# One-core attention and mixture-of-experts block: smaller routing batches, one more shared group behind the routed tiles, more read-back buffers, fewer register loads

## The diff under test

Routing works in eight batches of two token tiles, and GpSimd's scatters, gate products and subtractions are placed in other turns. The last-but-one batch is routed in turn 20 and its ranks computed there. Two shared groups (`NCA = 2`) run before the routed tiles and two behind them, one after the other. The read-back of results has 12 buffers in place of 4. In the routed tiles TensorE loads one list of ten registers per eight tiles in place of two lists of eight, and works the second offset out of it.

```diff
-NCA = 3
+NCA = 2
-RBM = 4
-BATCHES = [(0, 4), (4, 4), (8, 2), (10, 2), (12, 2), (14, 2)]
+RBM = 2
+NB = 12
+BATCHES = [(n, RBM) for n in range(0, NT, RBM)]
...
-        yc = w_f[:, 0:4 * TOPK * D].rearrange("p (s n) -> p s n", s=4)
+        yc = w_f[:, 0:NB * TOPK * D].rearrange("p (s n) -> p s n", s=NB)
...
-            return routed(b) + (2 if BATCHES[b][1] == RBM else 1)
+            return routed(b) + 1
...
-            for t in range(4):
+            for t in range(NB):
                 sp.dma_start(yc[:, t, :], y_dram[...]).then_inc(s_yl[t], 16)
...
-            early = {13: 3, 14: 3, 15: 3, 17: 4, 18: 4, 19: 4, 20: 6, 21: 5}
-            late = {12: 2, 13: 2, 14: 2, 15: 1, 16: 3, 17: 2, 18: 2, 19: 2}
-            gated = {7: (0, 1), 8: (2, 3), 9: (4, 5), 10: (6, 7)}
-            lows = {9: 0, 10: 1, 11: 2}
+            early = {10: 2, 11: 2, 12: 3, 13: 2, 14: 3, 15: 2, 16: 3, 17: 2, 18: 3, 19: 2, 20: 6, 21: 6}
+            late = {9: 2, 10: 2, 11: 2, 12: 1, 13: 2, 14: 1, 15: 2, 16: 1, 17: 2, 18: 1, 19: 2}
+            gated = {7: (0, 1), 8: (2, 3), 9: (4, 5), 10: (6,), 11: (7,)}
+            lows = {8: 0, 9: 1, 12: 2}
...
-            some(TOPK * (NT - 3) - done[0])
+            some(TOPK * (NT - 2) - done[0])
             choices(len(BATCHES) - 1)
             some(TOPK * NT - done[0])
...
 # VectorE behind the turns
             route_scores(b)
             route_groups(b)
-            add_shared(0, 0)
             route_top(b)
             route_weights(b)
             act_(2)
+            route_places(b)
             low(2)
+            tile_table()
+            add_shared(0, 0)
+            act_(3)
+            table_rows()
+            low(3)
             add_shared(0, 1)
-            route_places(b)
-            act_(3)
-            tile_table()
-            low(3)
             add_shared(1, 0)
-            act_(4)
-            table_rows()
-            low(4)
             add_shared(1, 1)
-            act_(5)
-            low(5)
-            add_shared(2, 0)
-            add_shared(2, 1)
...
 # VectorE behind the routed tiles
-            for nn in (6, 7):
-                act_(nn)
-                low(nn)
-                add_routed(2 * (nn - 6))
-                add_routed(2 * (nn - 6) + 1)
-            for t in range(4, TPC * NCA):
-                add_routed(t)
-            add_shared(3, 0)
-            add_shared(3, 1)
-            dve.wait_ge(s_fin, 2 * NC)
-            for t in range(TPC * NCA, NT):
-                add_routed(t)
+            for ci in range(NCA, NC):
+                for i in range(2):
+                    act_(2 * ci + i)
+                    low(2 * ci + i)
+                    add_routed(4 * (ci - NCA) + 2 * i)
+                    add_routed(4 * (ci - NCA) + 2 * i + 1)
+                add_shared(ci, 0)
+                add_shared(ci, 1)
+            for ci in range(NCA, NC):
+                dve.wait_ge(s_fin, 2 * ci + 2)
+                for t in range(TPC * ci, TPC * (ci + 1)):
+                    add_routed(t)
...
 # TensorE in front of the routed tiles
             gate_up(3)
-            finish(0, 1)
             ranks(len(BATCHES) - 1, True)
-            down(2)
...
-            gate_up(4)
+            down(2)
+            pe.wait_ge(s_tab, 1)
+            tr(banks[BK_C][0:4, 2 * P:3 * P], tab[:], ident).then_inc(s_tabt, 1)
+            finish(0, 1)
             down(3)
             finish(1, 0)
-            pe.wait_ge(s_tab, 1)
-            tr(banks[BK_C][0:4, 2 * P:3 * P], tab[:], ident).then_inc(s_tabt, 1)
-            gate_up(5)
             finish(1, 1)
-            down(4)
-            down(5)
...
-            offs = [registers(mybir.EngineType.PE, 1, 1, Tile(0, 0), (NE - 1) * GU),
-                    registers(mybir.EngineType.PE, 2, 3, Tile(0, 0), (NE - 1) * D)]
-            finish(2, 0)
-            finish(2, 1)
+            offs = [registers(mybir.EngineType.PE, 2, 3, Tile(0, 0), (NE - 1) * D, UN + 2)]
...
-                    if t.d % UN == 0 and j != 0:
-                        offs[0] = registers(mybir.EngineType.PE, 1, 1, t, (NE - 1) * GU)
-                        offs[1] = registers(mybir.EngineType.PE, 2, 3, t, (NE - 1) * D)
+                if t.d % UN == 0 and j != 0:
+                    offs[0] = registers(mybir.EngineType.PE, 2, 3, t, (NE - 1) * D, UN + 2)
+                downs, ups = offs[0][t.d % UN], offs[0][t.d % UN + 2]
...
-                                  w_f[:, bass.ds(offs[0][t.d % UN] + (2 * GU + 2 * F * k), 2 * F)], ...)
+                                  w_f[:, bass.ds(ups * 2 + (2 * GU + 2 * F * k), 2 * F)], ...)
...
 # TensorE behind the routed tiles
-            gate_up(6)
-            gate_up(7)
-            down(6)
-            down(7)
-            finish(3, 0)
-            finish(3, 1)
+            for ci in range(NCA, NC):
+                gate_up(2 * ci)
+                gate_up(2 * ci + 1)
+                down(2 * ci)
+                down(2 * ci + 1)
+                finish(ci, 0)
+                finish(ci, 1)
```

More of the change, by code:

```diff
@@ L289, in build @@
         s_fys = [sem(f"tile_stored{i}") for i in range(4)]
-        s_yl = [sem(f"results_loaded{i}") for i in range(4)]
+        s_yl = [sem(f"results_loaded{i}") for i in range(NB)]
         s_c1 = sem("results_halved")
@@ L383, in shifts, with registers @@
             return 32 * (n // 3 + 1) - (16 if n % 3 == 0 else 0)
-        def registers(engine, row, lag, t, top):
+        def registers(engine, row, lag, t, top, count=UN):
             return nc.values_load_multi_w_load_instructions(
-                reg_row[row:row + 1, lag, bass.ds(t.times(1), UN)], [engine], min_val=0, max_val=top,
+                reg_row[row:row + 1, lag, bass.ds(t.times(1), count)], [engine], min_val=0, max_val=top,
                 skip_runtime_bounds_check_because="the table of tiles holds no greater value")[1]
@@ L467, in _ @@
                 sp.dma_start(out[P * t:P * (t + 1), :], x_all[:, t, :]).then_inc(s_out, 16)
-                if t + 4 < NT:
-                    n = t + 4
-                    sp.dma_start(yc[:, t % 4, :], y_dram[TOPK * P * n:TOPK * P * (n + 1), :].rearrange("(p k) d -> p (k d)", k=TOPK)).then_inc(s_yl[t % 4], 16)
+                if t + NB < NT:
+                    n = t + NB
+                    sp.dma_start(yc[:, t % NB, :], y_dram[TOPK * P * n:TOPK * P * (n + 1), :].rearrange("(p k) d -> p (k d)", k=TOPK)).then_inc(s_yl[t % NB], 16)
             sp.wait_ge(s_out, 16 * NT)
@@ L513, in body @@
                         g.tensor_scalar(nm[:, i, 1:2], mv[:, 1, n6 % 2, 0:1], pw_out[:, i, 2:3], -1.0, ALU.mult, ALU.mult).then_inc(s_nm2, 1)
-                some(min(early.get(j, 0), 2))
-                for b in range(len(BATCHES) - 1):
+                some(min(early.get(j, 0), 1))
+                for b in range(len(BATCHES) - 2):
                     if j == chosen(b) + 1:
                         choices(b)
-                some(max(early.get(j, 0) - 2, 0))
+                some(max(early.get(j, 0) - 1, 0))
                 for i in gated.get(j, ()):
@@ L544, in body @@
                 some(late.get(j, 0))
+                if j == NT + 4:
+                    choices(len(BATCHES) - 2)
             def low(n):
@@ L891, in body @@
                 for b in range(len(BATCHES) - 1):
-                    if j == routed(b) + 1:
+                    if j == chosen(b):
                         route_groups(b)
-                    if j == chosen(b) and BATCHES[b][1] == RBM:
-                        route_weights(b)
+                if j == NT + 4:
+                    route_top(len(BATCHES) - 2)
+                    route_weights(len(BATCHES) - 2)
                 if j == NT + 4:
@@ L919, in body @@
                         route_scores(b)
-                    if j == routed(b) + 1:
+                    if j == chosen(b) and b < len(BATCHES) - 2:
                         route_top(b)
-                        if BATCHES[b][1] < RBM:
-                            route_weights(b)
+                        route_weights(b)
                 if j == NT + 4:
+                    route_places(len(BATCHES) - 2)
                     low(1)
@@ L978, in add_routed @@
             def add_routed(t):
-                y_ = yc[:, t % 4, :]
-                dve.wait_ge(s_yl[t % 4], 16 * (t // 4) + 16)
+                y_ = yc[:, t % NB, :]
+                dve.wait_ge(s_yl[t % NB], 16 * (t // NB) + 16)
                 v.tensor_tensor(y_[:, 0:2 * D], y_[:, 0:2 * D], y_[:, 2 * D:4 * D], ALU.add).then_inc(s_c1, 1)
@@ L1153, in _ @@
             ffn_rows(1)
[L1154 to L1158, removed]
             def tiles(t, j):
@@ L1177, in _ @@
             ftiles(act, tiles)
[L1178 to L1181, removed]
+            for ci in range(NCA, NC):
+                for nn in (2 * ci, 2 * ci + 1):
+                    silu(nn)
+                    high(nn)
+                ffn_rows(ci)
         @block.tensor
@@ L1313, in half_up @@
                     pe.wait_ge(s_wlo, 3)
```

(18 more changed lines are left out.)

## The program it belongs to

```python
def _route(hidden, gate_weight, bias):
    scores = jax.nn.sigmoid(hidden @ gate_weight.T)           # 16 experts in 4 groups
    scores_for_choice = scores + bias[None, :]
    grp = scores_for_choice.reshape(T, N_GROUP, epg)
    group_scores = jax.lax.top_k(grp, 2)[0].sum(-1)
    group_idx = jax.lax.top_k(group_scores, TOPK_GROUP)[1]    # 2 of 4 groups
    ...
    topk_idx = jax.lax.top_k(masked, TOP_K)[1]                # 4 of 16 experts
    return (jnp.take_along_axis(scores, topk_idx, axis=1), topk_idx)
...
g = jnp.einsum('th,nfh->ntf', hidden, gate_w)                 # 128 wide per expert
u = jnp.einsum('th,nfh->ntf', hidden, up_w)
act = jax.nn.silu(g) * u
routed = jnp.einsum('ntf,nhf,tn->th', act, down_w, weight_matrix)
out = routed + _swiglu(hidden, sh_gate_w, sh_up_w, sh_down_w) # shared expert, 256 wide
...
x = x + gb * out
```

## Baseline

| what | before |
|---|---|
| median of 3 runs | 450.8 us |
| the profiled execution: its own time / its span | 451.23 us / 449.4 us |
| busy: TensorE / VectorE / ScalarE / GpSimd | 365.7 / 265.0 / 227.7 / 237.5 us |
| chain that ended last: TensorE / VectorE / issue / ScalarE / GpSimd / DMA | 61 / 12 / 8 / 8 / 5 / 4 % |
| 64 row scatters (L567) on GpSimd | 63.6 us, 994 ns each |
| 60 to 260 us: granted clock, DMA share | 0.94, 0.23 |
| 290 to 380 us: granted clock | 1.00 |
| 410 to 420 us: TensorE busy, granted clock, DMA share | 5.44 us, 0.98, 0.70 |
| 420 to 430 us: TensorE busy, granted clock, DMA share | 4.04 us, 0.50, 0.88 |
| 430 to 440 us: VectorE busy, granted clock, DMA share | 8.11 us, 0.50, 0.97 |
| first load of a token tile's results: issued / VectorE's first addition | 412.10 / 415.96 us |
| last shared addition ends, then four token tiles' additions | 441.08 us |
| products of the shared group at full clock / at half clock | 0.23 / 0.43 us |

### Its profile

The page is one execution under the profiler, slowest core; times in us unless marked ns, Lnnn a source line. Parts: engine busy times, 40 slices in busy tenths (PEclk is TensorE's granted clock), DMA queues, the critical chain, the costliest instruction groups (busy, mean ns, idle before and its releaser), DMA issues.

```text
span 449.4 us, 10429 instructions
## 1 busy us (share of the span) xinstructions
PE 365.7 (81%) x2750; PEld 269.6 (60%) x2751; DVE 265.0 (59%) x878; ACT 227.7 (51%) x580; POOL 237.5 (53%) x420
## 2 busy tenths in 40 slices
PE   1889899998899998869797689899999989999300
PEld 1776566665566665436575477778777877776200
DVE  3327866569877989652665424454444544453886
ACT  1133577776667675542732246566556655561100
POOL 1113124565357756877777317776768577773000
PEclk9999999999999999985888969999999999999655
DMA  8833520000012211222126734544455454502995
GB/s 264 310 134 106 173 62 20 22 23 29 13 42 74 76 59 60 89 93 79 69 104 217 234 102 139 163 150 133 134 153 160 126 155 148 161 12 72 311 340 210
DMA packets 35239, 56.44 MB, mean 126 GB/s; under 512 B 6969, under 2 KB 26240, under 8 KB 35200
## 3 DMA queue, kind: packets, MB, share of 16 engines
q1 hardware_dynamic: 28288, 38.13, 26.9%
q0 software_dynamic: 6912, 17.84, 11.0%
HBM read 32.36 MB, written 24.53 MB: 127 GB/s over the span
## 4 chain that ended last, share of the span: by engine, by line
PE 61%; DVE 12%; issue 8%; ACT 8%; POOL 5%; DMA 4%; SPq 1%; POOLq 0%; DVEq 0%; ACTq 0%
PE bank L1551 16%; PE bank L1567 8%; PE bank L1541 4%; PE bank L1257 4%; PE bank L1381 4%; PE bank L1297 3%; POOL tokens_by_expert L567 3%; ACT scratch L1117 3%; PE bank L1282 2%; DMA w_f<-results_by_token 2%; PE bank L1560 2%; DVE w_f L981 2%; PE bank L1305 2%; PE bank L1413 2%; ACT ot L1135 2%
## 5 line engine op out<-in xcount | busy, mean ns | idle before, releaser
L596 POOL DMA_INDIRECT results_by_token<-scratch,isel x80 | 78.6, 982 | 49.1 <-DVE scratch L973 27.3
L1167 ACT ACTIVATE qt<-bank,mod_cols 128x128 f32<-128x128 f32 x160 | 64.5, 454 | 52.3 <-PE bank L1541 52.1
L1551 PE MATMUL bank<-w_f,qt 128*128 x320 | 85.6, 391 | 1.2 <-ACT qt L1167 0.7
L567 POOL DMA_INDIRECT tokens_by_expert<-zrow,idx x64 | 63.6, 994 | 18.2 <-issue 16.5
L959 DVE TENSOR_TENSOR qt<-qt,bank 128x128 f32<-128x128 f32 x80 | 23.0, 288 | 78.2 <-ACT qt L1175 78.2
L1551 PEld LDWEIGHTS bank<-w_f,qt 128*128 128x128 f32 x320 | 55.9, 195 | 7.6 <-issue 2.2
L1567 PE MATMUL bank<-w_f,qt 128*128 x160 | 47.9, 382 | 0.0
L692 DVE TENSOR_REDUCE mx<-bank 128x4 f32<-128x512 f32 x64 | 39.7, 682 | 8.0 <-PE bank L1257 7.6
L535 POOL TENSOR_TENSOR qk_s<-scratch 128x320 f32<-128x320 f32 x16 | 14.4, 897 | 55.8 <-DVE scratch L875 55.7
L1541 PE MATMUL bank<-cf_s,xt 128*128 128x128 f32 x160 | 31.7, 282 | 10.1 <-issue 10.1
L508 POOL TENSOR_TENSOR pw_out<-pw_in,cf_s 128x3 f32<-128x3 f32 x21 | 18.8, 896 | 39.3 <-issue 19.0
(11 more groups left out here) (194 smaller groups left out, 739.7 us busy)
## 6 DMA issues: line engine op xcount, KB each, us to landing
xt<-tokens_by_expert SPq DMA_DIRECT2D x80, 144.0 KB, 2.2
w_f<-results_by_token SPq DMA_DIRECT2D x16, 512.0 KB, 5.3
w_f<-in_wbig SPq DMA_DIRECT2D x16, 432.0 KB, 5.2
tokens_by_expert<-zpad SPq DMA_DIRECT2D x17, 144.0 KB, 2.5
x_all<-in_x SPq DMA_DIRECT2D x16, 128.0 KB, 3.1
out<-x_all SPq DMA_DIRECT2D x16, 128.0 KB, 3.7
results_by_token<-scratch,isel POOLq DMA_INDIRECT x80
scratch<-in_wmod SPq DMA_DIRECT2D x2, 512.0 KB, 6.4
```

The lines of the kernel that those rows point to most:

```text
L567: g.indirect_dma_start(out=z_dram, out_offset=bass.IndirectOffsetOnAxis(ap=idx[:, n, k:k + 1], axis=0), in_=zrow[:, n, :], in_offset=None) ...
L596: g.indirect_dma_start(out=y_dram, out_offset=bass.IndirectOffsetOnAxis(ap=isel[:, i:i + 1], axis=0), in_=fy[:, i % 4, :], in_offset=None, ...
L1167: a.activation(ht[:, i, k, :], banks[BK_FT + i][:, P * k:P * (k + 1)], ACT.Identity, bias=mod_cols[:, k:k + 1], scale=mod_cols[:, 2 + k:3 ...
L1551: last = mm(banks[BK_FG + i][:, 0:2 * F], ht[:, i, k, :], w_f[:, bass.ds(offs[0][t.d % UN] + (2 * GU + 2 * F * k), 2 * F)], start=(k == 0) ...
```

## Expected

It took waits through GpSimd's scatters to lead to the tiles, TensorE to be full in them, and a serial VectorE-TensorE chain behind: 450.8 - 9 - 5 + 13 = 449.8 us; predicted 449.6, between 442 and 457.

## Timing with the edit

Slower: a run takes 3.8% more time than it did.

The changed kernel takes 468.77 us (median of 4 runs, 468.38 to 469.46) against 450.97 us for the kernel before on the same chip: 1.0384 times as long, with a 95% interval of 1.0354 to 1.0413. It is 17.8 us slower.

A forecast was written before the change was run, and what follows sets the result against it.

The forecast's parts named there:

- the moved group lies in a serial chain: Behind the routed tiles: VectorE and TensorE wait for each other, eight token tiles are left at the end; 13 us more.
- the tiles begin 9 us earlier: Ahead of the routed tiles: spread scatters and one shared group off TensorE, less two more routing passes; 9 us gained.
- two more passes on VectorE: Ahead of the routed tiles: two more routing passes give back some of the gain; no separate size given.
- nine fewer scatters left from turn 16 on: From turn 16 to the routed tiles: spreading the scatters takes 11 us off GpSimd.
- TensorE having one group less: Ahead of the routed tiles: one shared group, about 36 products at 0.23 us, comes off TensorE.
- the register load: In the routed tiles on TensorE: one load in place of two saves about 0.5 us, ten times, 5 us.
- The buffers: Behind the routed tiles: twelve take away only about 1.7 us of load waits, already hidden behind the group.
- The prediction's way to slower: Turns in front stay bound by TensorE and ScalarE, tiles start only 4 us earlier, 455 us; slower given 0.41.

## Review

### Why the prediction was wrong

It was wrong: 449.6 us was predicted within 442 to 457, faster 0.50, and 468.77 us was measured. The stretch behind the routed tiles was forecast well; the start of the tiles was not. Of the 19.2 us between forecast and measurement, 15.3 us are the start of the tiles (9 us earlier forecast, 6.3 us later measured), 2.6 us the register loads (5 us forecast, 2.4 us measured) and 1.3 us the stretch behind the tiles (13 us forecast, 14.3 us measured).

**What made the kernel slower.** Two parts of the change, the shared group moved behind the routed tiles and the routing in pairs, of nearly the same size. The kernel before with only the shared group moved takes 462.36 us, 11.0 us more; with only the routing in pairs it takes 460.63 us, 9.3 us more; with only the register list and the read-back buffers 448.16 us, 3.2 us less. The sum, 17.1 us, is close to the 17.8 us of the whole change. By their intervals the first two are known to about 3.5 us each, so which of them is larger is not shown.

**Right: the moved group lies in a serial chain.** 13 us more behind the tiles was predicted, by walking the order in which VectorE and TensorE wait for each other: 6 us for four more token tiles left behind the last shared addition, 7 us of new waits and group work. 14.3 us was measured (41.30 to 55.58 us), 5.9 us of it behind the last shared addition and 8.4 us ahead of it. VectorE's waits there rise from 10.2 to 21.0 us, its work by 3.5 us. The mechanism holds: with the same work in another order, the second group's first products ahead of the first group's transposes and the additions inside the waits, the stretch takes 42.64 us and the kernel 455.94 us.

**Wrong, the step that failed: "I estimate that the tiles begin 9 us earlier."** They begin 6.3 us later (265.39 against 259.09 us). Two things were missing in that step.

First, the routing's cost was counted as two more passes on VectorE, and the turn in which they stand was not laid out. A pair has its groups, top and weights in one turn. VectorE's work in turn 8 rises from 6.22 to 9.86 us, TensorE's transposes in turn 9 wait 2.34 us for VectorE, and behind that TensorE runs 11.60 us at a mean granted clock of 0.56. Turns 8 to 17 take 118.88 us where they took 107.48. With pairs alone they take 113.73 us; with the weights put one turn later, and nearly the same VectorE time, 108.76 us. So the turns pay for steps that stand together. The other 5.1 us of the changed kernel (118.88 against 113.73 us) come mostly from turn 9, where the same wait is followed by the half clock in one kernel and not in the other; what decides that stays open. Nor is clustering the whole cost of the pairs: with the weights a turn later the kernel takes 458.28 us, only 2.35 us less than with pairs alone, and its tiles still begin 6.8 us later than before. About 3 us of that is GpSimd, which comes late to its step of a layer norm behind later places and more scatters; the rest was not traced.

In the Trainium skill, TensorE: Matmul & The Clock Gate, Part 1, the default state of the clock is throttled and activity releases it; the trace agrees at the end of the kernel before, where TensorE is busy 0.35 us from 440 us on and the granted clock is 0.50. In turn 9 of the changed kernel TensorE was busy 11.51 of 11.60 us at a mean of 0.56 before the clock was back at 1.00, and no row shows why that took so long.

Second, the gain was put down to GpSimd having nine fewer scatters left from turn 16 on (the schedule has ten fewer, 38 against 48) and to TensorE having one group less, as if these two released the tiles. In the kernel before three things end close together there. The third shared group on TensorE is what holds the tiles until 259.09 us; the scatters stand in the chain of waits only until 201 us. The first load lands by 256.35 us, so taking the group away can bring at most 2.7 us: with the group moved alone the tiles begin 2.2 us earlier, and TensorE stands 5.99 us waiting for the first load. And the loads wait not only for the last scatter (250.52 us) but also for 17 pad writes, which need the counts of the last batch and were issued until 250.74 us, so with the pads as they are fewer scatters alone would bring nothing (argued from these times, not run). In the changed kernel the chain goes through the pads: the first is issued at 249.49 us (241.38 before), 8.1 us later, behind turns that end 11.7 us later (199.61 against 187.87 us).

**Mis-sized: the register load.** One list in place of two was to save 0.5 us per eight tiles, 5 us in all. The period of eight tiles fell by 0.14 us, 14.46 to 14.32 us as a mean of seven, and the whole stretch of tiles by 2.4 us, of which these seven periods are 1.0 us. With one list a load still shows 0.80 to 0.94 us of issue, where two lists showed 0.92 to 1.25 us: ten registers in place of sixteen did not cut it in proportion.

**The buffers** were counted as nothing on the path behind the moved group. With the register list and the buffers alone, the group in its old place, the stretch behind the tiles shrank by 2.3 us, 1.8 us of it waits for loads. Behind the moved group they are worth less: 56.73 us with four buffers (the group moved alone) and 55.58 us with twelve (the whole change).

The prediction's way to slower, turns that stay bound by TensorE and ScalarE so that the tiles start only 4 us earlier, had the right stretch but the wrong sign: it did not allow the turns to become longer.

### What to carry to other kernels

A software pipeline whose turn is nearly full on one engine can pay for a cluster of small steps on another even when the total work hardly grows; lay out the work turn by turn, and try the steps of one batch in different turns. Then check what the later steps push back: here, in the one profile, 4.1 of the 5.0 us that the turns gained were lost again before the tiles began. When several chains end close together in front of a stage, shortening one of them brings only the distance to the next: find everything the stage waits for. Work moved behind a stage may need the engines' orders interleaved anew; here, with twelve buffers each time, the stretch took 39.03 us without the moved group, 55.58 us with it in sequence and 42.64 us interleaved.

### What the runs showed of the hardware

The same wait can be followed by two clocks. In turn 9 of the changed kernel and of the kernel with pairs alone TensorE waits 2.34 us; in the first the next 11.60 us ran at a granted clock of 0.56, in the second the turn's clock was 1.00, and the turns took 17.30 and 12.83 us. The rows do not show what decides it. It was hardly the chance of one execution: the run with the mixed order behind the tiles, whose turns are those of the changed kernel, took 17.29 us for turn 9 again (91.47 to 108.76).

Small VectorE instructions can be held up by GpSimd's. VectorE's timeline in turn 8 of the kernel after:

```profile
85.85 0.73 DVE L733 TENSOR_TENSOR r_ex<-r_ex,cf_s 128x32 f32<-128x32 f32 x1
86.61 0.65 DVE L734 TENSOR_TENSOR r_bufs<-r_bufs,r_ex 128x32 f32<-128x32 f32 x1
87.30 0.19 DVE L736 TENSOR_REDUCE gtmp<-r_bufs 128x8 f32<-128x32 f32 x1
87.52 0.96 DVE L738 TENSOR_SCALAR gtmp<-gtmp 128x8 f32<-128x8 f32 x1
```

and GpSimd's in the same stretch:

```profile
85.63 0.91 POOL L536 TENSOR_TENSOR qk_s<-scratch 128x320 f32<-128x320 f32 x1 [2.86 <-DVE scratch L878]
86.50 0.73 POOL L553 TENSOR_TENSOR h_lo<-rt,h_hi 128x256 fp32r<-128x256 f32 x1
87.19 1.27 POOL L543 TENSOR_TENSOR ws_lo<-w_f,ws_hi 128x512 fp32r<-128x512 f32 x1
```

The lines L733, L734 and L738, which take 0.19, 0.19 and 0.17 us in the same kernel at 224.94 to 225.62 us beside GpSimd's scatters, take 0.73, 0.65 and 0.96 us and each ends within 0.05 us of a GpSimd instruction. The reduction between them (L736) is not held: it takes 0.19 us inside GpSimd's third instruction. In the Trainium skill, SBUF — State Buffer, section "Who interferes with whom", the port pair that VectorE and GpSimd share is an exclusive lock held for a whole instruction; the trace agrees. About 1.8 us of turn 8's routing is such waiting (0.73 + 0.65 + 0.96, less 0.19 + 0.19 + 0.17).
